# First mamba: VectorE's E operand in PSUM, brought there by ScalarE

## The diff under test

E gets a second home. ScalarE still makes the group of four in SBUF, now called Es, and takes the Ln from it there. For each state it then copies one 128x864 tile into one of two PSUM buffers called E, which VectorE's three instructions use. To make room in PSUM, the pair banks go from four to two, and FIRST_PLAN spreads the pieces over steps 0 to 11. ScalarE makes its exponentials two states at a time in the first two steps of each four, the Ln in the third and the reciprocal's Exp in the fourth.

```diff
 FIRST_PLAN = {
-    0: ["u0", "u1", "u2"], 1: ["z0", "z1"], 2: ["o0", "z2", "c0"], 3: ["o1", "c1", "c2", "silu"],
-    4: ["x"], 5: ["d0", "d1"], 6: ["d2"], 7: ["plus"], 8: ["q"], 9: ["R"],
+    0: ["u0", "u1"], 1: ["u2", "z0"], 2: ["o0", "z1"], 3: ["o1", "z2", "c0"], 4: ["c1"], 5: ["c2"], 6: ["silu"],
+    7: ["x"], 8: ["d0", "d1"], 9: ["d2"], 10: ["plus"], 11: ["R", "q"],
 }
...
-        E = sb("E", [128, 2, HELD, WD])
+        Es = sb("Es", [128, 2, HELD, WD])
...
-        pairs = pt("pairs", [128, 4, BANK])
+        E = pt("E", [128, 2, 2 * BANK])
+        pairs = pt("pairs", [128, 2, BANK])
...
-                wait(act, s["X_done"], g - 2 * HELD + 1)
+                wait(act, s["copied"], g - 2 * HELD + 1)
...
+            def copy(b, n):
+                g = NST * b + n
+                act.wait_ge(s["E_done"], g + 1)
+                wait(act, s["X_done"], g - 1)
+                act.activation(E[:, n % 2, 0:WD], Es[:, fold(n), n % HELD, :], ACT.Copy).then_inc(s["copied"], 1)
...
-                act.activation(Q[:, f % 2], E[:, f % 2], ACT.Ln, bias=B.tiny[:]).then_inc(s["logE_done"], 1)
+                act.activation(Q[:, f % 2], Es[:, f % 2], ACT.Ln, bias=B.tiny[:]).then_inc(s["logE_done"], 1)
...
+            copy(0, 0)
             for b in range(NB):
                 for n in range(NST):
-                    after, state = divmod(NST * b + n + HELD, NST)
-                    if after < NB:
-                        make_E(after, state)
+                    if NST * b + n + 1 < NB * NST:
+                        copy(*divmod(NST * b + n + 1, NST))
+                    after, state = divmod(NST * b + n - n % HELD + HELD, NST)
+                    if after < NB and n % HELD < 2:
+                        for k in range(2):
+                            make_E(after, state + 2 * (n % 2) + k)
...
-                    if n % HELD == HELD - 1 and after < NB:
+                    if after < NB and n % HELD == 2:
                         logs(after, state // HELD)
...
-                    if n % HELD == HELD - 1 and after < NB:
+                    if after < NB and n % HELD == 3:
                         reciprocals(after, state // HELD)
...
-                e, x = E[:, fold(n), n % HELD, :], Q[:, fold(n), n % HELD, :]
+                e, x = E[:, n % 2, 0:WD], Q[:, fold(n), n % HELD, :]
                 dve.wait_ge(s["W_done"], g + 1)
-                dve.wait_ge(s["logE_done"], f + 1)
+                dve.wait_ge(s["copied"], g + 1)
```

More of the change, by code:

```diff
@@ L985, in first_mamba @@
             "conv_done", "silu_done", "xproj_full", "dbc_done", "bc_kept", "dt_full", "dtx_done",
-            "plus_done", "dtu_done", "R_done", "E_done", "logE_done",
+            "plus_done", "dtu_done", "R_done", "E_done", "logE_done", "copied",
             "Q_done", "W_done", "WE_done", "H_done", "X_done", "G_done", "sum_done", "yz_done", "out_full", "added")}
@@ L1008, in bank @@
         def bank(name, b):
-            return (FIRST_PAIRED.index(name) + (b + 1 if name[0] == "o" else b - 1) * len(FIRST_PAIRED)) % 4
+            return (FIRST_PAIRED.index(name) + (b + 1 if name[0] == "o" else b - 1) * len(FIRST_PAIRED)) % 2
         def fold(n):
@@ L1135, in make_E @@
                 for c in range(ND3):
-                    last = act.activation(E[:, fold(n), n % HELD, chunk(c)], R[b % 2][:, chunk(c)], ACT.Exp,
+                    last = act.activation(Es[:, fold(n), n % HELD, chunk(c)], R[b % 2][:, chunk(c)], ACT.Exp,
                                           scale=A[:, c, n:n + 1])
                 last.then_inc(s["E_done"], 1)
+            def copy(b, n):
[3 more added lines that the diff above has]
+                act.activation(E[:, n % 2, 0:WD], Es[:, fold(n), n % HELD, :], ACT.Copy).then_inc(s["copied"], 1)
             def logs(b, f):
@@ L1272, in _ @@
         def _(pe):
-            held = [None] * 4
+            held = [None] * 2
             def claim_pair(name, b, done, count):
```

## The program it belongs to

```python
def _mamba_forward(x, W_in, conv_w, conv_b, W_x, W_dt, b_dt, A_log, Dp, W_out):
    ...
    A = -jnp.exp(A_log)
    x_dbl = xi @ W_x
    delta, B, C = jnp.split(x_dbl, [DT_RANK, DT_RANK + N_STATES], axis=-1)
    delta = jax.nn.softplus(delta @ W_dt + b_dt)
    dA = jnp.einsum('bld,dn->bldn', delta, A)
    dB_u = jnp.einsum('bld,bld,bln->bldn', delta, xi, B)
    dA_shift = jnp.pad(dA[:, 1:], ((0, 0), (0, 1), (0, 0), (0, 0)))
    dA_cumsum = jnp.exp(jnp.flip(jnp.cumsum(jnp.flip(dA_shift, 1), axis=1), 1))
    x_ss = jnp.cumsum(dB_u * dA_cumsum, axis=1) / (dA_cumsum + 1e-12)
    y = jnp.einsum('bldn,bln->bld', x_ss, C) + xi * Dp
    return y * jax.nn.swish(res) @ W_out
```

## The kernel as it stood

| | us |
|---|---|
| median of 3 runs (range) | 20957.81 (20956.65 to 20963.94) |
| the profiled execution | 20958.34 |
| its span in the trace | 20956.5 |
| VectorE busy, whole span | 18375.8 (88%) |
| TensorE busy, whole span | 17636.4 (84%) |
| GpSimd busy, whole span | 17153.9 (82%) |
| ScalarE busy, whole span | 12636.3 (60%) |
| first start of E's first product on VectorE, last start of Q's product there | 171.5 and 1209.6 |

### Its profile

The page is one execution under the profiler, slowest core; times in us unless marked ns, Lnnn a source line. Parts: engine busy times, 40 slices in busy tenths (PEclk is TensorE's granted clock), DMA queues, the critical chain, the costliest instruction groups (busy, mean ns, idle before and its releaser), DMA issues. The chain is left out here.

```text
span 20956.5 us, 187869 instructions
## 1 busy us (share of the span) xinstructions
PE 17636.4 (84%) x54582; PEld 9829.1 (47%) x54582; DVE 18375.8 (88%) x12567; ACT 12636.3 (60%) x25309; POOL 17153.9 (82%) x9478
## 2 busy tenths in 40 slices
PE   5567888888888888888888888888888888888879
PEld 2244444444444444444444444444444444444446
DVE  6847999999999999999999999999999999999942
ACT  4525666666666666666666666666666666666621
POOL 5727888888888888888888888888888888888820
PEclk6669999999999999999999999999999999999989
DMA  1103343333333333333333344443333334334310
GB/s 46 36 22 87 103 101 101 102 102 100 102 102 100 102 103 100 103 102 100 102 102 101 101 102 101 101 102 101 101 102 102 101 102 102 101 101 103 100 41 4
DMA packets 950634, 1930.77 MB, mean 92 GB/s; under 512 B 119772, under 2 KB 136296, under 8 KB 949064
## 3 DMA queue, kind: packets, MB, share of 16 engines
q1 hardware_dynamic: 949608, 1918.75, 35.4%
HBM read 1902.09 MB, written 16.22 MB: 92 GB/s over the span
## 5 line engine op out<-in xcount | busy, mean ns | idle before, releaser
L455 POOL TENSOR_TENSOR tw_W<-tw_dtu,tw_Bs 128x864 f32<-128x864 f32 x6144 | 12273.3, 2018 | 960.3 <-DVE tw_E L678 738.4
L741 PE MATMUL tw_y<-tw_G,ident 128*128 128x512 f32 (+1 forms) x24576 | 10260.7, 545 | 1974.2 <-DVE tw_G L683 1258.0
L557 ACT ACTIVATE tw_E<-tw_dt,tw_A 128x288 f32<-128x288 f32 x17280 | 7744.0, 492 | 3306.0 <-DVE tw_G L683 3260.1
L678 DVE TENSOR_TENSOR_SCAN tw_E<-tw_E,tw_W 128x864 f32<-128x864 f32 x4608 | 9002.5, 1954 | 668.8 <-ACT tw_E L557 602.0
L741 PEld LDWEIGHTS tw_y<-tw_G,ident 128*128 128x128 f32 x24576 | 4476.9, 192 | 6872.2 <-issue 3498.7
L683 DVE TENSOR_TENSOR tw_G<-tw_E,tw_Cs 128x864 f32<-128x864 f32 x4608 | 4875.4, 1058 | 594.0 <-DVE tw_E L678 31.3
L464 POOL TENSOR_TENSOR tw_G<-tw_G,tw_Cs 128x864 f32<-128x864 f32 x1152 | 2318.4, 2013 | 993.5 <-DVE tw_G L676 985.8
L782 PE MATMUL tw_pairs<-tw_upad,tw_diag 128*128 128x288 f32 x9216 | 2469.9, 410 | 1.4 <-ACT tw_ucz L614 1.4
L676 DVE TENSOR_TENSOR_SCAN tw_G<-tw_E,tw_W 128x864 f32<-128x864 f32 x1152 | 2244.2, 1948 | 9.4 <-ACT tw_E L557 8.3
L782 PEld LDWEIGHTS tw_pairs<-tw_upad,tw_diag 128*128 128x128 f32 x9216 | 1746.6, 190 | 642.7 <-issue 5.5
L614 ACT ACTIVATE tw_ucz<-tw_pairs,tw_vecs 128x288 f32<-128x288 f32 x1152 | 576.3, 500 | 1881.1 <-PE tw_pairs L782 1881.1
(11 more groups left out here) (235 smaller groups left out, 11869.7 us busy)
## 6 DMA issues: line engine op xcount, KB each, us to landing
tw_Bs<-tw_kept SPq DMA_DIRECT2D x3072, 288.0 KB, 4.5
tw_Cs<-tw_kept SPq DMA_DIRECT2D x3072, 288.0 KB, 3.7
fm_Bs<-fm_kept SPq DMA_DIRECT2D x64, 288.0 KB, 4.5
fm_Cs<-fm_kept SPq DMA_DIRECT2D x64, 288.0 KB, 3.7
tw_w_in<-in_t_w_in SPq DMA_DIRECT2D x24, 576.0 KB, 4.8
tw_kept<-tw_dbc SPq DMA_DIRECT2D x384, 36.0 KB, 2.6
em_x<-in_xT SPq DMA_DIRECT2D x4, 1728.0 KB, 7.9
tw_w_out<-in_t_w_out SPq DMA_DIRECT2D x24, 288.0 KB, 4.0
```

Of the source, the lines that this page charges most:

```text
L455: pool.tensor_tensor(W[:, n % RING, :].rearrange("p (c t) -> p c t", c=ND3), dtu[blk % 2][:, d, :].rearrange("p (c t) -> p c t", c=ND3), B ...
L557: last = act.activation(decay(n)[:, chunk(c)], dt[blk % 2][:, d, chunk(c)], ACT.Exp, scale=A[:, d, c, n % NST:n % NST + 1])
L678: dve.tensor_tensor_scan(h, h, w, 0.0, ALU.mult, ALU.add).then_inc(s["H_done"], 1)
L741: last = pe.matmul(y[:, lo:hi], B.ident[:], G[:, n % RING, lo:hi], start=False, stop=(n == STEPS - 1), skip_group_check=True)
```

## A guess before measuring

ScalarE was taken to become the first mamba's bound, at 90 us a block. Savings of 280 and 55 us, less 10 to 15 us, left 320 us, 20638 us; predicted 20640 us, between 20585 and 20710 us.

## Timing with the edit

New time over old: 0.9825, so faster.

| | before | after |
|---|---|---|
| median of 4 runs, us (range) | 20957.23 (20954.02 to 20963.94) | 20591.85 (20590.7 to 20595.05) |
| ratio of the times (95% interval) | | 0.9825 (0.9808 to 0.9843) |
| span of the profiled execution, us | 20956.5 | 20593.3 |
| first start of E's product on VectorE, us | 171.5 | 178.9 |
| last gate product (yz) on VectorE, us | 1216.0 | 854.8 |

The kernel is 365 us faster, 20640 us was predicted. Nearly all of it lies in the first mamba: from the first product to the last gate it went from 1044.5 to 675.9 us, less 7.4 us of later start, which is 361 of the 363 us between the two spans.

The account below looks back on a forecast made before the run.

Parts of the forecast that it names:

- The mechanism: First mamba: VectorE and GpSimd hold each other up on SBUF; with E in PSUM, VectorE's 115.2 us a block become about 69.
- The block before: First mamba: a block of 16 states takes about 130 us before the change, with VectorE setting the pace.
- The new bound: First mamba: ScalarE becomes the bound, 66.7 us plus 14.7 us of copies, about 81 us, with gaps 90 us a block.
- 9 us of gaps: First mamba, per block: pipeline gaps, x-projection's wait behind SiLU and the wait for the suffix scan add some 9 us.
- seven blocks from 130 to 90 us give back 280 us: First mamba: every block but the last shortens from 130 to 90 us, together 280 us saved.
- The last block: End of the first mamba: with no later block to prepare, it falls to VectorE's 70 us or so, another 55 us saved.
- the fill and the narrower banks: First mamba: filling the first copy and having only two pair banks may cost 10 to 15 us.
- The way to the other side: First mamba: GpSimd slows VectorE despite PSUM, copies add 5 us a block, about 21000 us; slower by over 0.2%: chance 0.02.

## Review

### Why the prediction was right, and where its terms were off

The main cause of the measured outcome: VectorE's three instructions per state, with both inputs in SBUF, and GpSimd's two products had run one after the other; with one input in PSUM they run side by side. The kernel with everything changed but E kept in SBUF took 20907.6 us, with E in PSUM 20591.9 us: 316 of the 365 us.

- **The mechanism** was read from the durations of the same shapes in the tower stage (1.954 and 1.058 us against 3.54 and 2.28), which have one input in PSUM, beside a GpSimd "as busy". The rows named for that show no GpSimd, but the trace bears it out: 352.6 of 400 us from 5000 to 5400 us. The reading held: the scan took 1.962 us, the products 1.056 and 1.058 us, and GpSimd's two products 2.013 and 2.015 us. Cutting GpSimd's products to 8 columns brought VectorE to 1.99 and 1.06 us with all inputs in SBUF, so it was GpSimd and not SBUF as such. Giving only the last product two SBUF inputs again made only that one of VectorE's three longer, 1.06 to 1.73 us, and cost 33 us.
- **The block before** was taken as 130 us, a window's length. From one suffix scan to the next it was 133.2 us: 3 us a block too low.
- **The new bound** was said to be ScalarE, 66.7 + 14.7 = 81.4 us of work and 9 us of gaps, 90 us a block. The bound was named right: ScalarE was busy 78.5 of 86.7 us, and 69 us less work for it took 43 us off the first mamba in the profiled executions, 33 us off the median. Its size was off by 3.3 us a block, of which ScalarE's work is 2.9: the copy took 0.878 us and not 0.92, which makes 0.7 us. The other 2.2 us are, by an estimate from the timeline, overlap: a copy starts up to 0.10 us before the instruction ahead of it on ScalarE ends, and the next one up to 0.08 us before the copy ends. The 66.7 us were right, as they already were the work of a whole block of 133 us. The gaps were 8.2 us, near the 9 us allowed. The bound was also less pure than said: most of what those 69 us did not give back turned into waits for TensorE and VectorE.
- **The term that was mis-sized** is therefore "seven blocks from 130 to 90 us give back 280 us": a block gave 46.5 us (133.2 to 86.7), which makes 325 us, 45 us more. It is nearly all of the 48 us by which the forecast of 20640 us was too high; the smaller terms below about cancel.
- **The last block** was to fall from 130 to 70 us or so and to give 55 us (the difference is 60). From the gate in its second step to the last gate it went from 105.0 to 65.6 us, 39 us for 14 of its 16 steps, so by an estimate from 120 to 75 us for all, 45 us. With nothing left to prepare it had been shorter than the others before the change too, which the forecast left out. The late start was 7.4 us, where 10 to 15 us had been set down for the fill and the narrower banks; the sum used 15.
- **The schedule** was given no part of its own in the forecast. The plan of the pieces and the order of ScalarE's work, with E left in SBUF and no copies, took 20906.6 us: 50 us or so of the 365. VectorE's waits for the Ln and the reciprocal fell from 101 to 21 us. Before, once a block, ScalarE came to the Ln only behind the convolution's results, with SiLU between it and the reciprocal, and VectorE waited 9.2 and 4.3 us. Which part of the schedule mended that was not separated. The effect of E in PSUM under the old schedule was not tried; the two parts need not add up in that order.
- **The way to the other side**, that GpSimd holds VectorE up as much with an input in PSUM, did not come about: beside GpSimd's products the scan took 1.961 to 1.962 us in all 128 cases.

### What to carry to other kernels

Where VectorE and GpSimd both look busy and the same instruction has two durations, look in the timeline for starts that overlap: if the sum of the two engines' bare durations is near the length of a step (8.1 and 7.4 us here), they may be working almost as one engine. One PSUM input for VectorE undid that here, and a copy of 0.88 us a state on a ScalarE that was idle half the time paid for 3.1 us a state saved on VectorE and 2.0 us on GpSimd. Count what the copy does to ScalarE, as it became the new bound. Measure a period from one marker instruction to the next, not from a window laid over it.

### What the runs showed of the hardware that was not expected

- ScalarE's 128x864 copy took 877 ns (median) into PSUM in the changed kernel and 922 ns into SBUF in the kernel that differs from it by the place of E alone. The Trainium skill, "ScalarE: Activation LUTs", section "Step-by-step: what each stage is for", calls PSUM the faster destination for ScalarE; the runs agree, by 45 ns.
- The suffix scan, with both inputs in SBUF, still holds GpSimd up in the changed kernel. In the timeline the scan starts at 414.86 us, 0.05 us before GpSimd's product of delta and u; the scan keeps its 1.96 us and the product takes 3.72 instead of 2.0 us:

```profile
414.91 3.72 POOL L1109 TENSOR_TENSOR fm_dtu<-fm_dt,fm_ucz 128x864 f32<-128x864 f32 x1 [4.04 <-ACT fm_dt L1199]
```

- TensorE's granted clock in a block rose from 0.63 to 0.74 in one and 0.82 in the next, with the same matmuls in two thirds of the time: it lay between its two levels (1.2 and 2.4 GHz) before and after, for a larger share on the higher one. TensorE was busy 52% of a block before (69.8 of 133.2 us), 71% and 64% after.
